# A DCT kernel: stage 1 of half of three groups in eight as three f16 products

### What is the reference?

```python
def gn(v, G=32, eps=1e-5):
    g = v.reshape(B, G, C // G, H, W)
    m = mean(g, axis=(2, 3, 4)); s = var(g, axis=(2, 3, 4))
    return ((g - m) / sqrt(s + eps)).reshape(v.shape)

def dct2(x):                      # Wx, Wy: 128 x 128 DCT matrices
    y = einsum('bchw,vw->bchv', x, Wx)
    return einsum('bchv,kh->bckv', y, Wy)

out = x + dct2(gn(x))
```

### Which lines change?

From batch 4 on, in the groups at places 3, 5 and 7 (183 groups), the first bank of stage 1 (images 0 to 3) is computed as three f16 products of x under the group's scale. ScalarE writes `xh` (f16) and `x_scaled` (float32), each 128x512, three groups earlier, right after its copies of t; GpSimd subtracts them into `xl`, after the low half and the corner of that group and ahead of any split of sums. ScalarE's copies of that bank then use the constant 1/D_GAIN. Two buffers are used in turn.

```diff
@@ -42,6 +42,8 @@
 T_BANKS = 3
 SPLIT_RING = 3
 STAGE2_LAG = 2
+X_RING_HALVES = 2
+X_SPLIT_LAG = 3
 RESIDUAL_LAG = 2
 T_GAIN = 64.0
 D_GAIN = 64.0
@@ -62,6 +64,8 @@
 CHAIN_AHEAD = 7
 STATS_AHEAD = CHAIN_AHEAD + BATCH
 SINGLE_LOADS = 4
+HALVED_PLACES = (3, 5, 7)
+FIRST_HALVED_BATCH = 4
 CHAIN = 17
 BF_PARTS = 3
 SPLIT = 4
@@ -112,6 +116,9 @@
         t_sb = sbuf("t_sb", [P, T_RING, COLS], F32)
         th = sbuf("th", [P, SPLIT_RING, COLS], F16)
         tl = sbuf("tl", [P, SPLIT_RING, COLS], F16)
+        xh = sbuf("xh", [P, X_RING_HALVES, BANK], F16)
+        xl = sbuf("xl", [P, X_RING_HALVES, BANK], F16)
+        x_scaled = sbuf("x_scaled", [P, X_RING_HALVES, BANK], F32)
         dct = sbuf("dct", [P, P], F32)
         dh = sbuf("dh", [P, P], F16)
         dl = sbuf("dl", [P, P], F16)
@@ -149,6 +156,9 @@
         waits_passed = sem("waits_passed")
         root_done = sem("root_done")
 
+        xh_done = sem("xh_done")
+        xl_done = sem("xl_done")
+
         t_done = sem("t_done")
         t_copied = sem("t_copied")
         tl_done = sem("tl_done")
@@ -181,6 +191,20 @@
 
         def chain_first(m):
             return FIRST_CHAINS[m] if m < len(FIRST_CHAINS) else starts[m] - CHAIN_AHEAD
+
+        def halved(g):
+            m, _, i = place_in_batch(g)
+            return m >= FIRST_HALVED_BATCH and i in HALVED_PLACES
+
+        halved_groups = [g for g in range(groups) if halved(g)]
+        halved_number = {g: k for k, g in enumerate(halved_groups)}
+
+        def x_split_at(g):
+            return g + X_SPLIT_LAG if g + X_SPLIT_LAG in halved_number else None
+
+        def last_user(g):
+            k = halved_number[g]
+            return halved_groups[k - X_RING_HALVES] if k >= X_RING_HALVES else None
 
         chain_starting = {chain_first(m): m for m in range(len(FIRST_CHAINS), len(sizes))}
 
@@ -347,10 +371,21 @@
                     halves = [th[:, g % SPLIT_RING, cols], t_sb[:, g % T_RING, cols]]
                     t = t_ps[n % T_BANKS][:, :]
                     act.wait_ge(t_done, n + 1)
+                    gain = 1.0 / D_GAIN if bank == 0 and halved(g) else inverse[:, b, 1, i:i + 1]
                     for into in halves:
-                        last = nc.scalar.activation(into, t, ACT.Identity,
-                                                    scale=inverse[:, b, 1, i:i + 1])
+                        last = nc.scalar.activation(into, t, ACT.Identity, scale=gain)
                     last.then_inc(t_copied, 1)
+
+            def split_x(g):
+                (m, b, i), k = place_in_batch(g), halved_number[g] % X_RING_HALVES
+                act.wait_ge(chain_done, m * CHAIN + 12)
+                if last_user(g) is not None:
+                    act.wait_ge(t_done, 2 * last_user(g) + 1)
+                    act.wait_ge(xl_done, halved_number[g] + 1 - X_RING_HALVES)
+                for into in (xh[:, k, :], x_scaled[:, k, :]):
+                    last = nc.scalar.activation(into, x_ring[:, slot(g), 0:BANK], ACT.Identity,
+                                                scale=inverse[:, b, 1, i:i + 1])
+                last.then_inc(xh_done, 1)
 
             def store(g):
                 s = slot(g) // PAIR
@@ -385,6 +420,8 @@
                 if m is not None:
                     take_root(m)
                 copy_t(g)
+                if x_split_at(g) is not None:
+                    split_x(x_split_at(g))
             store(groups - PAIR - 1)
             store_part(groups - 2, 0, IMAGES)
             store_part(groups - 1, 0, IMAGES // 2)
@@ -401,6 +438,15 @@
                 pool.sem_inc(waits_passed)
                 nc.gpsimd.tensor_tensor(tl[:, g % SPLIT_RING, :], t_sb[:, g % T_RING, :], th[:, g % SPLIT_RING, :],
                                         ALU.subtract).then_inc(tl_done, 1)
+
+            def low_of_x(g):
+                k = halved_number[g] % X_RING_HALVES
+                pool.wait_ge(xh_done, halved_number[g] + 1)
+                if last_user(g) is not None:
+                    pool.wait_ge(t_done, 2 * last_user(g) + 1)
+                pool.sem_inc(waits_passed)
+                nc.gpsimd.tensor_tensor(xl[:, k, :], x_scaled[:, k, :], xh[:, k, :],
+                                        ALU.subtract).then_inc(xl_done, 1)
 
             def take_mean_off(g):
                 s, (m, b, i) = slot(g), place_in_batch(g)
@@ -433,6 +479,8 @@
             for g in range(groups):
                 low_of_t(g)
                 take_mean_off(g)
+                if x_split_at(g) is not None:
+                    low_of_x(x_split_at(g))
                 if g in FIRST_PARTS:
                     split(*FIRST_PARTS[g])
                 for which, place in enumerate(PARTS_PLACES):
@@ -445,14 +493,24 @@
             def stage1(g):
                 s = slot(g)
                 pe.wait_ge(*arrival(g))
+                if halved(g):
+                    pe.wait_ge(xl_done, halved_number[g] + 1)
                 for i in range(IMAGES):
                     n = 2 * g + i // (BANK // P)
                     first = i % (BANK // P) == 0
                     if first and n >= T_BANKS:
                         pe.wait_ge(t_copied, n - T_BANKS + 1)
-                    last = nc.tensor.matmul(t_ps[n % T_BANKS][:, i % (BANK // P) * P:(i % (BANK // P) + 1) * P],
-                                            x_ring[:, s, i * P:(i + 1) * P], dct[:, :],
-                                            start=first, stop=True, skip_group_check=True)
+                    cols = slice(i % (BANK // P) * P, (i % (BANK // P) + 1) * P)
+                    into = t_ps[n % T_BANKS][:, cols]
+                    if halved(g) and i < BANK // P:
+                        k = halved_number[g] % X_RING_HALVES
+                        nc.tensor.matmul(into, xh[:, k, cols], dh[:, :], start=first, stop=False, skip_group_check=True)
+                        nc.tensor.matmul(into, xh[:, k, cols], dl[:, :], start=False, stop=False, skip_group_check=True)
+                        last = nc.tensor.matmul(into, xl[:, k, cols], dh[:, :], start=False, stop=True,
+                                                skip_group_check=True)
+                    else:
+                        last = nc.tensor.matmul(into, x_ring[:, s, i * P:(i + 1) * P], dct[:, :],
+                                                start=first, stop=True, skip_group_check=True)
                     if (i + 1) % (BANK // P) == 0:
                         last.then_inc(t_done, 1)
 
```

### Where does the old version spend its time?

One profiled execution on the slowest core, in us unless ns is written; L12 is line 12 of the kernel. 1 busy time (PEld: TensorE's weight loads), 2 busy tenths in 40 slices (PEclk: granted clock), 3 DMA queues, 4 the chain that ended last, 5 costly groups with the idle time before them and its releaser, 6 DMA issues.

```text
span 1670.5 us, 52042 instructions
## 1 busy us (share of the span) xinstructions
PE 1639.4 (98%) x20610; PEld 1631.1 (98%) x20610; DVE 1433.8 (86%) x2644; ACT 1252.9 (75%) x2114; POOL 1263.6 (76%) x1549
## 2 busy tenths in 40 slices
PE   6899999999999999999999999999999999999998
PEld 5899999999999999999999999999999999999998
DVE  6898888888888888888888888888888888888874
ACT  4577777777777777777777777777777777777775
POOL 4677777777777777777777777777777777777775
PEclk8999999999999999999999999999999999999999
DMA  9999999999999999999999999999999999999966
GB/s 282 355 344 338 329 335 334 330 330 328 333 334 332 329 330 329 342 329 327 332 330 331 329 329 331 336 332 326 332 335 330 328 330 329 336 332 330 334 176 177
DMA packets 667072, 540.29 MB, mean 323 GB/s; under 512 B 8272, under 2 KB 536784, under 8 KB 666832
## 3 DMA queue, kind: packets, MB, share of 16 engines
q10 hardware_dynamic: 528416, 268.45, 55.3%
q1 hardware_dynamic: 138416, 268.52, 49.3%
HBM read 268.50 MB, written 268.44 MB: 321 GB/s over the span
## 4 chain that ended last, share of the span: by engine, by line
PE 96%; DVE 2%; DMA 0%; issue 0%; ACT 0%; POOL 0%; SPq 0%; DVEq 0%; POOLq 0%; ACTq 0%
PE t_ps L453 55%; PE y_ps L467 13%; PE y_ps L469 13%; PE y_ps L470 13%; DVE part_stats L222 1%; DVE x_ring L302 1%; DMA x_ring<-x_dram 0%; ACT th L351 0%; PE chain_ps L480 0%; ACT t_sb L351 0%; POOL tl L402 0%; SPq L200 0%; DVE chain_ps L237 0%; POOL first_rest L425 0%; POOL bf_parts L429 0%
## 5 line engine op out<-in xcount | busy, mean ns | idle before, releaser
L402 POOL TENSOR_TENSOR tl<-t_sb,th 128x1024 f16<-128x1024 f32 x512 | 1093.9, 2137 | 350.5 <-ACT t_sb L351 188.8
L453 PE MATMUL t_ps<-dct,x_ring 128*128 128x128 f32 x8192 | 1030.6, 279 | 10.8 <-DMA x_ring<-x_dram 5.8
L351 ACT ACTIVATE th<-t_ps,inverse 128x512 f16<-128x512 f32 x1024 | 704.8, 688 | 374.0 <-PE t_ps L453 363.4
L453 PEld LDWEIGHTS t_ps<-dct,x_ring 128*128 128x128 f32 x8192 | 959.2, 193 | 11.6 <-ACT t_sb L351 5.8
L302 DVE SCALAR_TENSOR_TENSOR x_ring<-y_ps,undo,x_ring 128x1024 f32<-128x1024 f32 x513 | 656.7, 1280 | 183.5 <-PE y_ps L470 183.3
L467 PE MATMUL y_ps<-dh,th 128*128 128x128 f16 x4096 | 713.0, 219 | 2.4 <-POOL tl L402 1.4
L470 PE MATMUL y_ps<-dh,tl 128*128 128x128 f16 x4096 | 713.3, 219 | 0.0
L469 PE MATMUL y_ps<-dl,th 128*128 128x128 f16 x4096 | 713.2, 219 | 0.0
L351 ACT ACTIVATE t_sb<-t_ps,inverse 128x512 f32<-128x512 f32 x1024 | 706.0, 689 | 0.0
L222 DVE BATCH_NORM_STATS2 part_stats<-x_ring 128x6 f32<-128x512 f32 x1024 | 652.5, 680 | 4.0 <-DMA x_ring<-x_dram 4.0
L467 PEld LDWEIGHTS y_ps<-dh,th 128*128 128x128 f16 x4096 | 401.7, 98 | 4.7 <-issue 1.7
(11 more groups left out here) (25 smaller groups left out, 206.9 us busy)
## 6 DMA issues: line engine op xcount, KB each, us to landing
out_dram<-x_ring ACTq DMA_DIRECT2D x255, 1024.0 KB, 9.7
x_ring<-x_dram SPq DMA_DIRECT2D x254, 0.5 KB, 9.7
x_ring<-x_dram SPq DMA_DIRECT2D x4, 512.0 KB, 6.4
out_dram<-x_ring ACTq DMA_DIRECT2D x1, 512.0 KB, 5.7
out_dram<-x_ring ACTq DMA_DIRECT2D x2, 256.0 KB, 5.0
dct<-dct_dram SPq DMA_DIRECT2D x1, 64.0 KB, 1.9
```

The source lines that it names most:

```text
L351: last = nc.scalar.activation(into, t, ACT.Identity, scale=inverse[:, b, 1, i:i + 1])
L402: nc.gpsimd.tensor_tensor(tl[:, g % SPLIT_RING, :], t_sb[:, g % T_RING, :], th[:, g % SPLIT_RING, :], ALU.subtract).then_inc(tl_done, 1)
L453: last = nc.tensor.matmul(t_ps[n % T_BANKS][:, i % (BANK // P) * P:(i % (BANK // P) + 1) * P], x_ring[:, s, i * P:(i + 1) * P], dct[:, :], ...
```

### How fast was the old version?

| | before |
|---|---|
| time, median of 3 | 1673.47 us (1672.32 to 1674.09) |
| profiled execution's own time | 1672.27 us |
| its span | 1670.5 us |
| TensorE (PE) busy | 1639.4 us, 98% |
| VectorE (DVE) busy | 1433.8 us, 86% |
| ScalarE (ACT) busy | 1252.9 us, 75% |
| GpSimd (POOL) busy | 1263.6 us, 76% |
| low half of t on GpSimd, 128x1024 | 512 of 2137 ns |
| copies of t on ScalarE, 128x512 | 2048 of 688 to 689 ns |
| idle ScalarE before `th`, for stage 1 | 363.4 us |
| idle GpSimd before `tl`, for `t_sb` | 188.8 us |

### What did the forecast say?

The prediction took TensorE to bound the steady part, with its 48 us saving spent waiting for GpSimd. A batch going from 25.53 to about 25.6 us adds 5 us: 1678 us expected, range 1655 to 1692.

### Faster or slower?

| | before | after |
|---|---|---|
| time, median | 1673.09 us (1672.32 to 1674.09) | 1678.8 us (1677.48 to 1679.17) |
| span of the profiled execution | 1670.5 us | 1677.4 us |
| TensorE matmuls (PE) busy | 1639.4 us | 1628.2 us |
| TensorE weight loads (PEld) busy | 1631.1 us | 1598.6 us |
| ScalarE busy | 1252.9 us | 1421.2 us |

A forecast was written before the change was run, and what follows sets the result against it.

The forecast's parts named there:

- TensorE bounds the kernel, so a shorter stage 1 is worth its full size if nothing else waits: TensorE, steady part 900 to 1500 us: always busy, 96% of the last chain; saving 48 us if nothing else waits.
- A halved group saves 0.265 us, 48 us in all: Stage 1 on TensorE: four images at 0.166 instead of 0.232 us; 0.8 us a batch, 48 us over 61 batches.
- ScalarE catches up and does not matter: ScalarE: two added 128x512 passes, about 1.25 us, after a copy leaving 0.76 us idle; caught up in the group between.
- GpSimd works without a gap and is ready 14.8 us after the start of place 2: GpSimd from S2+3.91 (S2: place 2's stage 1 start): three low halves, two subtractions, two splits; TensorE came at S2+14.52 before.
- The forecast of 1.1 us: GpSimd's new 128x512 subtraction: half of 2.14 us plus the fixed cost seen in the 0.20 us corner.
- Between places 2 and 7 TensorE's savings are lost, and only place 7 gives something back: TensorE: place 7 begins 16.3 us after place 2, not 15.94; only place 7's halved group gives 0.265 us back.
- The sum: 5 us more: Whole kernel: batch from 25.53 to about 25.6 us, 61 x 0.1 = 5 us more; slower given 0.55.
- The other side, about 1640 us if the totals come in time: Subtraction nearer 0.8 us, totals in time: batch keeps 0.5 us or more, about 1640 us; faster given 0.32.

### Why was the prediction right?

The kernel became 5.7 us slower (1673.09 to 1678.8 us). **The main cause: the new 1.15 us subtraction stands ahead of GpSimd's split of sums at places 2 and 4 of every batch, so that TensorE waits twice in each batch for the totals that it takes in program order.** A batch is eight groups, "place" a group's number in it from 0 to 7; the split is the short chain of four GpSimd operations whose result TensorE adds up in a total, after stage 1 of places 4 and 6. The three halved groups, those with f16 products in stage 1, stand at places 3, 5 and 7 of each of 61 batches. With the split put first and nothing else moved the kernel took 1632.52 us, 46.3 us less. With the subtraction left out in 181 of 183 groups it took 1632.75 us.

- *TensorE bounds the kernel, so a shorter stage 1 is worth its full size if nothing else waits.* Right: with the f16 products alone, the passes over x and the subtractions left out in 181 of 183 groups (whose products read old halves), the kernel took 1632.77 us, 40.1 us less than the kernel before beside it.
- *A halved group saves 0.265 us, 48 us in all.* Too large by a fifth: 40.1 us over 183 groups is 0.22 us. The term that was mis-sized is the float32 image. It was read as 1.86 us of weight loads over eight images, 0.232 us. But 1.86 us goes to the end of the last load, and the total behind it starts 1.78 us after the first (805.70 to 807.48 in the kernel before), so an image costs 0.2225 us. Its three products cost 3 x 0.0555 us, which leaves a saving of 0.056 us an image, 0.224 us a group, 41 us. The forecast hardly felt this, because most of the saving is waited away.
- *ScalarE catches up and does not matter.* Right: with its two passes left out in 181 groups the kernel took 1677.52 us against 1678.8, about 1 us less when each is compared with the kernel before beside it, though ScalarE was busy 201 us less.
- *GpSimd works without a gap and is ready 14.8 us after the start of place 2.* Right: the trace after has 14.83 us, and place 7 begins 16.28 us after place 2, where 16.3 was forecast and 15.94 was the distance before. The subtraction took 1150 ns, and 1.11 us from its start to the next. The forecast of 1.1 us fits, but not its own sum: half of 2.14 us plus the whole 0.20 us of the corner (the small subtraction on one partition) would be 1.27 us. Half of 2.14 us with half of a fixed 0.17 us (worked out below) is 1.15 us, and the next operation starts 0.04 us before that one ends.
- *Between places 2 and 7 TensorE's savings are lost, and only place 7 gives something back.* Right, and this is the sharpest test: with the products at place 7 alone the kernel took 1678.86 us, the same as with all three. With no products but all the added work it took 1691.87 us, 13.1 us more than with them, or 0.21 us in each of 61 batches: the saving of one halved group, not of three. The first wait adds up the same way: 1.11 us of new work, less the 0.98 us between split and total before, plus the 0.22 us by which place 3 became shorter, plus 0.05 us from the end of the split to the total, make the 0.40 us measured.
- *The sum: 5 us more.* Right, with some luck in how close it came. Over the batches between 250 and 1600 us (starts of stage 1 in both traces), place 7 begins 16.27 instead of 15.95 us after place 2, 0.32 us more; the halved group at place 7 gives 0.22 back. That leaves 0.10 us a batch (25.59 instead of 25.49 us), or 6 us over 61 batches; measured 5.7. The forecast had 16.3 less 15.94, 0.36, and gave 0.265 back: both are 0.04 us too large and cancel. Its 61 x 0.1 is 6 us, not the 5 that it wrote.
- *The other side, about 1640 us if the totals come in time.* Its condition did not hold, since the subtraction took 1.15 and not 0.8 us. Where the order made the totals come in time, the kernel reached 1632.52 us.

The totals of busy time would not have told this. TensorE's matmuls fell by only 11.2 us (1639.4 to 1628.2), its weight loads by 32.5 us (1631.1 to 1598.6). The Trainium skill, page "Perfetto Trace Analysis", section "Identifying the Most-Contended Engine", says that matmul busy time is a poor measure of headroom on TensorE and that the share of weight loads is a better one. This trace agrees: 98% against 95% of the span for the loads, where the matmuls show 98% against 97%. The same section advises working first on the most contended engine. That was done, and the products by themselves are worth 40 us. But no busy share shows that the order of work on another engine takes the saving away.

The 1.1 us forecast for the subtraction came from the duration of the 128x1024 one. The Trainium skill, page "GPSIMD Engine Reference", section "3.1 Elementwise — side-by-side cycle accounting", gives 4497 ns for a float32 add with N=2048, so an estimate from it is 2.2 ns an element. The two sizes of subtraction here, 2134 ns for 1024 and 1150 ns for 512, give 1.92 ns an element with f16 outputs and a fixed 0.17 us; the measurement decides.

### What carries over to other kernels?

When work is added to an engine with idle time, do not ask only whether its total fits. Find each short chain on that engine whose result another engine takes at a fixed place in program order, measure its slack (here about 1 us from the end of the split to the total), and put the new work behind that chain when the slack is shorter than the work. A saving ahead of that place eats slack too, since the other engine then comes earlier (0.22 us here). Where the busiest engine waited at such a place here, what it saved ahead of that place was lost one for one, so count only the savings that lie behind the last wait. Take the cost of pipelined instructions from start to start of what follows, not from a merged row that runs to the end of its last one.

### What did the runs show of the hardware?

On ScalarE a copy of a 128x512 PSUM bank with a constant scale took 603 to 608 ns. With a scale read per partition it took 688 to 689 ns in the kernel before and 695 to 699 ns in the kernel after. The passes over x in SBUF with a scale per partition took 732 to 736 ns. GpSimd's 128x1024 subtraction took the same before and after, 2137 and 2134 ns, with ScalarE 75% and 85% busy and VectorE 86% in both. TensorE's 128x128 image by the 128x128 DCT matrix cost 0.2225 us in float32 and 0.166 us as three f16 products, from start to start, at a granted clock of 1.00.
